# Cross-attention and mixture of experts on one core: weight loads behind the inputs, products of zeros ahead of the first real ones

## The diff under test

SyncE issues the load of the sorting constants, then waits until the input of sequence 3 (the last one) has landed, and only then issues the two loads of `wall`; the clearing of `xs` follows as it did before. TensorE first waits for the `blank` tile of zeros that POOL fills, and multiplies it by itself 7 times (128x128 by 128x128) into a bank that nothing reads at that time; then come the product for the keys and the rest as before, with 6 such products behind the product for the values, 3 behind the `xt` of sequence 0 and 2 behind its `q`.

```diff
@@ sync
             for b in range(2, B):
                 sp.dma_start(xin[:, b], ...).then_inc(in_x[b], 16)
+            sp.dma_start(srt[:, :], pick_const).then_inc(in_sort, 16)
+            sp.wait_ge(in_x[B - 1], 16)
             sp.dma_start(wall[:, :, 0:F], ...).then_inc(in_up, 16)
             sp.dma_start(wall[:, :, F:2 * F], ...).then_inc(in_down, 16)
-            sp.dma_start(srt[:, :], pick_const).then_inc(in_sort, 16)
             sp.wait_ge(blank_ready, 1)
@@ tensor, attention
                     last.then_inc(xt_done, 1)
+                    if b == 0:
+                        keep_running(3)
...
                     nc.tensor.matmul(tb[b][:, :], wq_s[:, :], xnt[:, :], start=True, stop=True).then_inc(q_done, 1)
+                    if b == 0:
+                        keep_running(2)
@@ tensor, ahead of the first product
+            def keep_running(n):
+
+                for _ in range(n):
+                    nc.tensor.matmul(sc_b[:, 0:P], blank[:, :], blank[:, :], start=True, stop=True)
+
+            pe.wait_ge(blank_ready, 1)
+            keep_running(7)
             pe.wait_ge(in_keys, 16)
@@ tensor, behind the product for the values
                     last.then_inc(v_done, 1)
+                    keep_running(6)
```

## The computation

```python
x = x + xattn(layernorm(x), ctx, ctx, mask)       # q@Wq+bq, softmax over 32 keys, @Wo+bo
t = layernorm(x)
logits = t @ router_w.T + router_b                # 8 experts, best 2, weights normalised
out = sum over the best 2 of weight * (silu(t @ w_up[e].T) @ w_down[e].T)
x = x + out + silu(t @ shared_up.T) @ shared_down.T
```

## The kernel as it stood

| | |
|---|---|
| median of 3 runs (lowest to highest) | 180.06 us (178.65 to 181.55) |
| the profiled execution's own time | 179.44 us |
| its span in the profile | 177.6 us |
| TensorE matmul busy | 146.2 us (82%) |
| DVE, ACT, POOL busy | 93.1, 81.9, 77.2 us |
| mean granted TensorE clock | 0.942 |
| DMA moved | 26.12 MB |

### One profiled run, no edit

The page is one execution under the profiler, slowest core; times in us unless marked ns, Lnnn a source line. Parts: engine busy times, 40 slices in busy tenths (PEclk is TensorE's granted clock), DMA queues, the critical chain, the costliest instruction groups (busy, mean ns, idle before and its releaser), DMA issues.

```text
span 177.6 us, 2649 instructions
## 1 busy us (share of the span) xinstructions
PE 146.2 (82%) x854; PEld 104.6 (59%) x854; DVE 93.1 (52%) x310; ACT 81.9 (46%) x149; POOL 77.2 (43%) x104
## 2 busy tenths in 40 slices
PE   0779996857999642599898899989939999999991
PEld 0525452535548422254698888946839897747771
DVE  0873799874599964038978026143305342222923
ACT  3336578676466741520777934634124161343230
POOL 1676989245006778720771000337777000673000
PEclk9999999998799998555999999999987999999999
DMA  5999920000000159719219835034999352411101
GB/s 159 254 355 347 344 78 2 4 2 0 0 0 30 50 207 358 279 46 279 90 44 333 288 136 162 4 103 125 316 366 334 135 191 83 172 46 44 59 0 59
DMA packets 26701, 26.12 MB, mean 147 GB/s; under 512 B 1984, under 2 KB 20032, under 8 KB 26688
## 3 DMA queue, kind: packets, MB, share of 16 engines
q1 hardware_dynamic: 24720, 22.42, 38.1%
q0 software_dynamic: 1536, 3.15, 5.3%
q10 hardware_dynamic: 432, 0.40, 1.5%
HBM read 8.40 MB, written 7.60 MB: 90 GB/s over the span
## 4 chain that ended last, share of the span: by engine, by line
PE 55%; issue 12%; DVE 11%; POOL 10%; ACT 7%; DMA 2%; DVEq 0%; ACTq 0%; POOLq 0%
PE y L812 10%; PE hid L787 10%; PE hid L799 9%; PE y L822 8%; POOL xs L416 6%; DVE rowsum L618 3%; PE turn_b L858 2%; PE sc_a L871 2%; PE sc_b L871 2%; DMA xin<-in_x 2%; PE y L769 2%; POOL rstd L378 2%; DVE stats L556 1%; PE sc_a L907 1%; PE turn_a L871 1%
## 5 line engine op out<-in xcount | busy, mean ns | idle before, releaser
L477 ACT ACTIVATE silu<-hid 128x512 f32<-128x512 f32 (+1 forms) x44 | 25.2, 587 | 33.0 <-PE hid L787 19.7
L416 POOL DMA_INDIRECT xs<-xn,row_of x24 | 23.7, 987 | 25.1 <-DVE row_of L692 18.2
L426 POOL DMA_INDIRECT yg<-ys,row_of x24 | 22.8, 950 | 26.1 <-DMA ys<-xg 19.4
L812 PEld LDWEIGHTS y<-wall,silu 128*128 128x128 f32 x192 | 22.4, 192 | 2.9 <-issue 2.9
L799 PE MATMUL hid<-xgt,wt 128*128 128x128 f32 x152 | 20.3, 291 | 3.9 <-issue 2.7
L812 PE MATMUL y<-wall,silu 128*128 128x128 f32 x192 | 22.4, 275 | 0.0
L787 PE MATMUL hid<-x2c,wall 128*128 128x512 f32 x48 | 22.4, 606 | 0.0
L799 PEld LDWEIGHTS hid<-xgt,wt 128*128 128x128 f32 x152 | 19.1, 204 | 5.0 <-issue 4.4
L706 DVE COPY xg<-y 128x512 f32<-128x512 f32 (+1 forms) x10 | 6.6, 664 | 22.7 <-PE y L822 22.7
L732 DVE SCALAR_TENSOR_TENSOR x<-y,comb,x 128x128 f32<-128x128 f32 x32 | 9.0, 345 | 18.2 <-PE y L812 18.1
L822 PE MATMUL y<-wt,silu 128*128 128x128 f32 x152 | 18.0, 275 | 0.0
(11 more groups left out here) (140 smaller groups left out, 218.7 us busy)
## 6 DMA issues: line engine op xcount, KB each, us to landing
wt<-wall SPq DMA_DIRECT2D x38, 256.0 KB, 3.3
xg<-xs SPq DMA_DIRECT2D x8, 256.0 KB, 4.2
ys<-xg SPq DMA_DIRECT2D x8, 256.0 KB, 2.9
xs<-blank SPq DMA_DIRECT2D x1, 1472.0 KB, 10.6
wall<-in_w_up_t SPq DMA_DIRECT2D x1, 1152.0 KB, 10.5
wall<-in_w_down_t SPq DMA_DIRECT2D x1, 1152.0 KB, 13.1
xin<-in_x SPq DMA_DIRECT2D x4, 256.0 KB, 6.5
out<-x SPq DMA_DIRECT2D x4, 256.0 KB, 2.2
```

What stands on the lines that cost most here:

```text
L416: nc.gpsimd.indirect_dma_start(xs[g], bass.IndirectOffsetOnAxis(ap=row_of[g][:, n:n + 1], axis=0), xn2[:, b, j], None).then_inc(rows_sent[ ...
L426: nc.gpsimd.indirect_dma_start(yg[:, SORTED.index(b), c, j], None, ys[g], bass.IndirectOffsetOnAxis(ap=row_of[g][:, n:n + 1], axis=0)).the ...
L477: nc.scalar.activation(silu[:, n % 2, half, 0:w], hid[half][:, 0:w], ACT.Silu).then_inc(silu_ready, 1)
L812: last = nc.tensor.matmul(y[k % 2][:, j * D:(j + 1) * D], silu[:, n % 2, c, j * P:(j + 1) * P], wall[:, e, F + c * P:F + (c + 1) * P], sta ...
```

## On the chip

Faster: a run takes 0.58% less time than it did.

| | before | changed |
|---|---|---|
| median of 20 runs each (lowest to highest) | 179.72 us (178.29 to 183.58) | 178.26 us (176.96 to 180.11) |
| ratio, changed to before (95% interval) | | 0.9942 (0.9916 to 0.9968) |
| the profiled execution's own time / its span | 179.44 / 177.6 us | 178.23 / 176.4 us |
| mean granted TensorE clock of the profiled execution | 0.942 | 0.929 |

The kernel became faster by 0.6%, about 1.0 us by the ratio (1.5 us by the medians). That is within 2% and about a third of the 3.2 us forecast. Executions more than 1.5% above the fastest of their kernel (7 of the 20 before, 1 of the 20 changed) are left out of all ratios, and the profile of the products alone, further down, is of one such execution.

A forecast was written before the change was run, and what follows sets the result against it. The prediction took slow TensorE products on the chain of waits to bound the first 21 us, with busy DVE behind. Gains of 1.22, 1.21 and 0.84 us (3.3, put at 3.2) took 180.06 to 176.9 us, between 174.0 and 179.8.

The forecast's parts named there:

- within 2%: Whole kernel: the outcome band of a time within 2% of before, given a chance of 0.55.
- the 3.2 us forecast: Whole kernel: time saved by faster TensorE products in the first 21 us, 180.06 less 3.2 giving 176.9 us.
- That the first products run at half speed and steady work speeds them up: First 21 us on TensorE: 128x512 products take 2.09 and 2.08 us, about 0.87 us if steady work speeds it up.
- The size of the early gain, put at 3.2 us: First 21 us: query and first score product give 1.22 and 1.21 us, next score product 0.84; sum put at 3.2.
- The sum: Sequence 0's query and first score products at about 0.87 us each, plus the next score product's gain: 3.3 us, put at 3.2.
- What follows hangs on it, so the 3.2 us should reach the end: Behind the early chain: DVE, busy 9.86 of 10 us, starts its run earlier, not shorter, carrying 3.2 us to the end.
- a later low stretch: Later stretch at a granted clock of 0.52: may shift by a microsecond or two either way.
- That the later loads cost nothing: Expert weight loads: issued later at no cost, as the experts are first used some 20 us after they land.
- The danger named: TensorE stays slow: six zero products last until about 10.2 us, five later ones overrun by about 1.2 us; 182.3 us.

The follow-up runs named there:

- the products alone: The changed kernel's products of zeros, with the loads back in the order of the kernel before: 178.9 us (10 runs), ratio 0.9942 (0.9897 to 0.9987).

## Afterwards

### Why the prediction was partly right, and 2 us too hopeful

The main cause of the outcome: the products of zeros do bring TensorE to its faster speed some 13 us sooner and give the work a lead of 2.6 to 2.9 us; a low stretch of the clock, about 39 to 46 us into the kernel, then becomes twice as long (6.8 us at a granted clock of 0.50 against 3.4 us) and takes 1.2 us of that lead back. This is shown in the traces by filling TensorE's waits ahead of it with 12 more products of zeros. The clock stayed at 1.00, and the time from the second layer norm of sequence 1 to POOL's first indirect DMA, 11.28 us before and 12.52 us with the change, became 10.65 us. With the same 12 products in the kernel before it became 10.65 us too. The whole time went to 177.02 us, 0.9887 of before (0.9825 to 0.9949), where the change alone is at 0.9942 (0.9916 to 0.9968); these intervals overlap. Why the clock fell 4.2 us sooner, more than the work had moved, stays open.

- That the first products run at half speed and steady work speeds them up: right. The query and first score product of sequence 0 went from 2.09 and 2.08 us to 1.12 and 1.13 us. The Trainium skill, "TensorE: Matmul & The Clock Gate", section "What's actually happening", says that the slow state is the default and activity releases it; the trace agrees, as 14 instructions of zeros took 3.35 us (0.24 us each) and the next 12 took 1.50 us (0.125 us each).
- The size of the early gain, put at 3.2 us: nearly right. DVE's third score tile (the masking of the third score product) started 2.86 us sooner in the first pair of profiles and 2.87 us in the second. The sum took 0.87 us for the query and first score product, which is the pace of products that follow one another without a wait; each stands behind a wait and took 1.12 to 1.13 us, so they gave 0.97 and 0.95 us and not 1.22 and 1.21. In one kernel without early products that tile started at 19.62 instead of some 20.4 to 20.8 us, so in some executions the lead is nearer 2 us.
- "What follows hangs on it, so the 3.2 us should reach the end": this step failed. The lead reached the end of the second layer norm of sequence 1 (2.60 us) and then shrank to 1.36 us by POOL's first indirect DMA, which sends the first rows, since the router products of sequence 0 took 1.87 instead of 1.28 us and the first score product of sequence 2 took 1.78 instead of 1.18 us. Work moved sooner was priced at the durations that it had in the old trace, but the clock that gave those durations did not move along with it.
- The trace before had the sign: a granted clock of 0.94 from 34 to 44 us and of 0.89 from 44 to 54 us. The prediction named only a later low stretch (0.52 from 70 to 74 us), which kept its size: the clock is 0.74 over 66 to 92 us in both kernels.
- That the later loads cost nothing: right. With the loads moved alone the kernel took 179.71 us, 1.0031 of before (0.9984 to 1.0079); with the products alone it was at 0.9942 of before, the same as both together. The moved weights land by 19.7 us and are first used at 47.7 us.
- The danger named, zero products that run late at half speed, did not come: the six behind the values took 1.50 us, not 3.1, and ended before the layer norm.
- The rest, from 1.36 us at the first indirect DMA to about 1.0 us in the ratio, lies within what executions differ by: a second profile of the changed kernel lost 1.6 us on the first in one later low stretch, at about 131 to 137 us. It stays open what sets the length of that one.

### What to carry to other kernels

Filling TensorE's first waits with products on a tile of zeros can give back about what the slow products cost on the path (here 2.9 us by the third score tile), but follow the lead forward through the granted clock, stretch by stretch: where the clock falls after a partly idle stretch, moving work sooner can put more of it inside the low stretch. A few products in the waits ahead of such a fall (here 12, each group short enough to end within its wait) kept the clock up in both kernels that had them, by one profile each, and delayed nothing that the profiles show. Where an unnamed stretch of the chain grows, compare the same instruction's duration in both traces before looking for a new wait.

### What the runs showed of the hardware that was not expected

- The granted clock reads 1.00 from the first microsecond of both kernels, while TensorE is slow there: the first score product takes 2.08 us in the kernel before and 1.13 us in the changed one. The slow start shows in durations only. The Trainium skill, "TensorE: Matmul & The Clock Gate", section "Seeing it yourself", warns that recorded clock events can't always be trusted; the trace agrees.
- Products of a tile of zeros by itself, read by nobody, are enough to bring and to keep the faster speed: 0.24 us an instruction, then 0.125 us.
- The clock fell to 0.50 in the changed kernel at about 38.7 us, without a longer pause than 1.24 us in the microseconds before it: TensorE was busy 3.65 of the 6 us from 33 to 39 us. With products of zeros in these waits (busy 5.05 of the 6 us) it did not fall.
- The early speed-up came at different times in the four profiles without early products, whose code for TensorE in the first 20 us is the same but for one wait that is over early: the query product of sequence 1, where the speed changes, took 1.02, 1.44, 1.52 and 1.84 us, and the third score tile started at 19.62, 20.67, 20.38 and 20.78 us.
